# Expert stage of a two-layer decoder: a new order of DVE's and PE's sittings, the combine in two halves, gelus over two PSUM banks

## The chip, the cores and the metric

The kernel runs on one core of a Trainium2 chip. The metric is device time in microseconds (us) of one execution. A core has TensorE (PE in the profile, its weight loads PEld), VectorE (DVE), ScalarE (ACT), GpSimd (POOL) and SyncE (SP, which here only issues DMAs). Each engine runs its own list of instructions in order and meets the others through semaphores: an instruction can wait until a semaphore has reached a count, and can raise one when it is done. PE writes into PSUM, eight banks of 512 fp32 values for each of 128 partitions.

## The reference

The model is a decoder of two layers on x of 64 sequences x 128 tokens x 128 values. Each layer is attention, cross attention and a mixture of experts, and each of these six adds its result to x. The change lies in the third, the experts of the first layer:

```
h = layernorm(x) @ Wm + bm
t = h split into 8 heads of 16 values          # every head of every token is routed alone
w = softmax(t @ expert_emb)                    # 16 experts
topw, topi = top_k(w, 2)
hmid = gelu(t @ W1[e] + b1[e])  for all 16 e   # 16 -> 64
eo   = hmid @ W2[e] + b2[e]                    # 64 -> 16
comb = eo[topi[0]] * topw[0] + eo[topi[1]] * topw[1]
x    = x + (heads joined) @ Wo + bo
```

## The kernel before

The six parts are six phases, one after the other. The phase of interest is `experts_phase` (lines 834 to 1270), about 1010 to 1725 us of the span. It takes four sequences (512 tokens) in a step, 16 steps in all, and computes all 16 experts for all heads; the choice is a weight, zero for the experts that were not chosen.

A step has 32 numbered slots, `n` = 0 to 31, on PE, ACT and DVE alike. In slot n PE does `first_layer` (line 1164): two matmuls side by side, which fill banks 2n and 2n+1 (modulo five) of `hid_ps`. ACT does the two gelus of that pair (line 994), bank after bank, into `act_out`, and each raises `act_ready` by one. Four slots are a unit u (0 to 7): in slots 1 and 2 of each unit PE does `second_layer` (line 1174, four narrow matmuls at once, twice, since fp32 takes two passes) for the unit before, into the two banks of `exp_ps`, and one slot later DVE multiplies each bank by the weights (`weigh`, line 1041, into `prod`, which holds four units). A pair may be started when its banks are free: `bank_free` (line 1157) makes PE wait until gelu 2n-4 is done, which is the first gelu of the pair before the last.

Between these stand the sittings, each at a fixed slot. They share one PSUM bank, `misc`, so their order is fixed. On PE: `combine(O, 1)` at 3 (sums the products of the last four units of step O, two before this one), `route_logits` at 7, `project_out` at 13, `combine(M, 0)` at 19 (first four units of the step before, M, whose experts run in this step), `transpose_chosen` at 23, `transpose_input` of the next step at 27, `project_h` of the next step at 31. A combine has two halves of eight matmuls each: units 0 and 2 of the four, then 1 and 3. It waits once, until all four units are weighed.

On DVE: `take_h` at 0, the sum of the combine at 4, layernorm statistics at 5, `choose_top` and `key_first` at 8, `mark_first` at 12, `share_of` and `top_second` at 13, `add_y` at 15, `key_second` at 16, `mark_chosen` and `normalise` at 17, the copy into `combA` at 20, into `wT` at 24, `take_lnT` at 28. In each slot `weigh` (slots 2 and 3 of a unit) comes ahead of the sitting. So the two weighings of unit 3, in slots 18 and 19, stand behind `mark_chosen` and `normalise` of slot 17.

ACT loads its table twice in slot 12, since the softmax's exponential and the layernorm's logarithm need another table than the gelu. POOL splits h, adds the bias to x and divides the shares. SP issues the DMAs: h into `h_stack`, the weights through DRAM into `spread`.

Of the kernel before, what the change touches and what calls it, by code (L numbers as in the profile page):

```python
# [41 lines left out]
def need(eng, sem, value):  # L42

    if not isinstance(value, int) or value > 0:
        eng.wait_ge(sem, value)
# [763 lines left out]
class ExpertPhase:  # L809
# [9 lines left out]
    def live(self, s):  # L819
        return not s.static or 0 <= s.off < self.steps_n  # L820
# [13 lines left out]
def experts_phase(nc, x_sb, const, ins):  # L834
# [3 lines left out]
    with ExitStack() as ctx:  # L838
# [44 lines left out]
        def unit_of(u):  # L883

            return (0, 2, 1, 3)[u // 2], u % 2
# [10 lines left out]
        with nc.Block() as block:  # L896
# [67 lines left out]
            @block.scalar  # L964
            def _(act):
                def rstd_of(s):
                    act.wait_ge(mv_done, s.count(1, 1))
                    act.activation(logvar[:, s.ring, :], mv[:, s.ring, :, 1], ACT.Ln, bias=const["eps_ln"][:]).then_inc(logvar_done, 1)
                    act.wait_ge(logvar_done, s.count(1, 1))
                    act.activation(rstd[:, s.ring, :], logvar[:, s.ring, :], ACT.Exp, scale=-0.5).then_inc(rstd_done, 1)  # L970

                act.preload_act_table_set("natural_log_exp_and_others")
                rstd_of(Step(0, 0))
                act.wait_ge(prepared, 1)

                def step(t):
                    M = t.back(1)
                    for n in range(PAIRS):
                        u = n // 4
                        if n == 12 and (live(t) or live(t.back(-1))):  # L980
                            act.preload_act_table_set("natural_log_exp_and_others")
                            if live(t):
                                act.wait_ge(shifted_ready, t.count(1, 1))
                                need(act, chosen_ready, t.count(1, 0))
                                act.activation(expd[:], shifted[:], ACT.Exp).then_inc(expd_ready, 1)
                            if live(t.back(-1)):
                                rstd_of(t.back(-1))
                            act.preload_act_table(ACT.Gelu)
                        if live(M):
                            act.wait_ge(hid_mm, M.count(2 * PAIRS, 2 * n + 2))  # L990
                            if n % 4 == 0:
                                need(act, exp_mm, M.count(8 * UNITS, 8 * (u - 1)))
                            for k in (2 * n, 2 * n + 1):
                                act.activation(act_out[:, k % 16, :], hid_ps[:, k % HID_BANKS, :], ACT.Gelu).then_inc(act_ready, 1)  # L994

                ph.run_steps(act, step)

            @block.vector
            def _(dve):
# [41 lines left out]
                def weigh(s, u, g):  # L1041
                    jj, half = u // 2, u % 2
                    dve.wait_ge(exp_mm, s.count(8 * UNITS, 8 * u + 4 * g + 4))
                    if g == 0:
                        if u % 4 == 0:
                            dve.wait_ge(spread_in[s.ring][u // 4], s.half(128, 1))
                        need(dve, comb_mm, s.count(16, 8 if u >= 4 else 0))
                    dve.scalar_tensor_tensor(out=prod[:, u % 4, g, :], in0=exp_ps[:, g, :], scalar=b2[:, half:half + 1],  # L1048
                                             in1=spread[s.ring][:, 4 * jj + 2 * g + half, :], op0=ALU.add, op1=ALU.mult).then_inc(prod_ready, 1)

                def take_lnT(t):
                    dve.wait_ge(xnT_mm, t.count(1, 1))
                    dve.tensor_copy(lnT[:], misc[:]).then_inc(lnT_ready, 1)
# [51 lines left out]
                    dve.tensor_tensor(xs, misc[:], xs, ALU.add).then_inc(y_added, 1)  # L1105

                take_lnT(Step(0, 0))

                def step(t):
                    M, O = t.back(1), t.back(2)  # L1110
                    for n in range(PAIRS):
                        s, u = unit_before(M, n // 4)
                        if n % 4 in (2, 3) and live(s):
                            weigh(s, u, n % 4 - 2)
                        if n == 0 and live(t):
                            take_h(t)
                        if n == 4 and live(O):
                            dve.wait_ge(comb_mm, O.count(16, 16))
                            dve.wait_ge(combA_ready, O.count(1, 1))
                            need(dve, y_mm, O.count(1, 0))  # L1120
                            dve.tensor_tensor(combT[:], misc[:], combA[:], ALU.add).then_inc(comb_ready, 1)
                        if n == 5 and live(t.back(-1)):
                            stats_of(t.back(-1))
                        if n == 8 and live(t):
                            choose_top(t)
                            key_first(t)
                        if n == 12 and live(t):
                            mark_first(t)
                        if n == 13 and live(t):
                            share_of(t)  # L1130
                            top_second(t)
                        if n == 15 and live(O):
                            add_y(O)
                        if n == 16 and live(t):
                            key_second(t)
                        if n == 17 and live(t):
                            mark_chosen(t)
                        if n == 17 and live(t.back(-1)):
                            normalise(t.back(-1))
                        if n == 20 and live(M):  # L1140
                            dve.wait_ge(comb_mm, M.count(16, 8))
                            need(dve, comb_ready, M.count(1, 0))
                            dve.tensor_copy(combA[:], misc[:]).then_inc(combA_ready, 1)
                        if n == 24 and live(t):
                            dve.wait_ge(chosen_mm, t.count(1, 1))
                            need(dve, w_stored, t.count(16, 0))
                            dve.tensor_copy(wT[:], misc[:]).then_inc(wT_ready, 1)
                        if n == 28 and live(t.back(-1)):
                            take_lnT(t.back(-1))

                ph.run_steps(dve, step)
# [2 lines left out]
            def _(pe):  # L1154
# [24 lines left out]
                        pe.matmul(exp_ps[32 * i:32 * i + 32, g, :], w2[:, 4 * half + i, :], act_out[:, (8 * u + 2 * i + g) % 16, :], start=True, stop=True,  # L1179
                                  tile_position=(0, 32 * i)).then_inc(exp_mm, 1)  # L1180

                def combine(s, part):
                    pe.wait_ge(prod_ready, s.count(2 * UNITS, 8 * part + 8))
                    for half in range(2):
                        for u in (4 * part + half, 4 * part + half + 2):
                            for g in range(2):
                                j = unit_of(u)[0] + 4 * g
                                q = j // 2
                                pe.matmul(misc[32 * q:32 * q + 32, :], gather[:, j % 2, :], prod[:, u % 4, g, :], start=(half == 0), stop=(half == 1),
                                          tile_position=(0, 32 * q)).then_inc(comb_mm, 1)  # L1190

                def transpose_input(t):
                    pe.wait_ge(xn_done, t.count(1, 1))
# [39 lines left out]
                def step(t):  # L1233
                    M, O, N = t.back(1), t.back(2), t.back(-1)
                    for n in range(PAIRS):
# [4 lines left out]
                        if n % 4 in (1, 2):  # L1240
                            s, u = unit_before(M, n // 4)
                            if live(s):
                                second_layer(s, u, n % 4 - 1)
                        if n == 3 and live(O):
                            if live(t):
                                pe.wait_ge(hT_ready, t.count(1, 1))
                                pe.wait_ge(hhi_ready, t.count(1, 1))
                            elif t.static:
                                pe.wait_ge(wT_ready, ph.steps_n)
                                if not live(M):  # L1250
                                    pe.wait_ge(combA_ready, ph.steps_n)
                            combine(O, 1)
                        if n == 7 and live(t):
                            route_logits(t, O)
                        if n == 13 and live(O):
                            project_out(O, t)
                        if n == 19 and live(M):
                            if live(O):
                                pe.wait_ge(y_added, O.count(1, 1))
                            if live(t):  # L1260
                                pe.wait_ge(shifted_ready, t.count(1, 1))
                            combine(M, 0)
                        if n == 23 and live(t):
                            transpose_chosen(t, M)
                        if n == 27 and live(N):
                            transpose_input(N)
                        if n == 31 and live(N):
                            project_h(N)

                ph.run_steps(pe, step)  # L1270
# [462 lines left out]
```

## Time and profile before

| | |
|---|---|
| runs | 3529.94, 3532.6, 3532.66 us; median 3532.6 |
| profiled execution | 3535.1 us, span 3533.4 us |
| busy in the span | PE 2944.5 (83%), DVE 2160.9 (61%), ACT 1853.7 (52%), POOL 962.2 (27%) |
| mean granted TensorE clock | 0.92 of full speed |
| line 994, gelus | 1024, 617 ns each in the mean |
| line 1171, first layer | 1024 matmuls, 498 ns each |
| line 1179, second layer | 2048 matmuls, 638 ns each, four at a time |

A matmul row that is joined from several gives the time from the first start to the last end; side by side they overlap. "idle before <-releaser" is how long the engine had nothing running ahead of a row, and what ended it. "issue" means that the profile shows no wait. The granted clock is a share of TensorE's full speed, 2.4 GHz; it has two levels here, 1.0 and 0.5.

### The profile page before, as it was taken

How to read it: one execution, taken by the hardware profiler on the slowest of the kernel's cores; microseconds unless marked ns; L12 is line 12 of the kernel's file. 1: busy time of each engine (PE TensorE's matmuls, PEld its weight loads, DVE VectorE, ACT ScalarE, POOL GpSimd, SP SyncE). 2: the span in 40 equal slices, each digit the busy share in tenths (PEclk: the TensorE clock that was granted, in tenths of full speed). 3: DMA queues.
4: the chain of work that ended last, by engine and by line, in shares of the span. 5: the costliest groups of instructions: out<-in, count | busy, mean ns of one | idle time of the engine just before them, and what ended most of it. 6: DMA issues, size and time to landing. Idle time of an engine off the chain costs nothing. (4 is left out here: it accounts for less than half of the span.)

```text
span 3533.4 us, 63926 instructions
## 1 busy us (share of the span) xinstructions
PE 2944.5 (83%) x17280; PEld 1672.9 (47%) x17280; DVE 2160.9 (61%) x5015; ACT 1853.7 (52%) x3702; POOL 962.2 (27%) x1530
## 2 busy tenths in 40 slices
PE   4788768999758888888577878886999959999997
PEld 2444434555422222222144444443555538888886
DVE  4676746666456666666355655554666646666664
ACT  2343426666548888888444545453666643333332
POOL 3333323333200000000255555642343410000000
PEclk9999979999969999999778888887999979999999
DMA  4434333334245656656254454442443420000001
GB/s 90 62 54 60 56 57 83 85 83 87 56 90 114 120 118 117 119 116 122 58 66 62 61 61 61 62 58 59 85 87 85 89 58 1 1 0 0 0 0 48
DMA packets 240144, 237.58 MB, mean 67 GB/s; under 512 B 154189, under 2 KB 208463, under 8 KB 235699
## 3 DMA queue, kind: packets, MB, share of 16 engines
q1 hardware_dynamic: 197555, 170.54, 26.1%
q0 software_dynamic: 42496, 65.92, 10.8%
q8 instruction: 44, 0.72, 0.1%
q14 instruction: 49, 0.40, 0.0%
HBM read 85.43 MB, written 8.39 MB: 27 GB/s over the span
## 5 line engine op out<-in xcount | busy, mean ns | idle before, releaser
L994 ACT ACTIVATE f_act_out<-f_hid 128x512 f32<-128x512 f32 x1024 | 523.6, 617 | 143.4 <-PE f_hid L1171 140.4
L447 ACT ACTIVATE c_probs<-c_bank 120x512 f32<-120x512 f32 x512 | 288.8, 590 | 301.9 <-PE c_bank L757 298.4
L587 DVE TENSOR_REDUCE c_negmax<-c_bank 128x4 f32<-128x480 f32 x512 | 317.7, 649 | 141.5 <-PE c_bank L744 141.4
L1374 ACT ACTIVATE f_silu<-f_bank 128x512 f32<-128x512 f32 x256 | 151.7, 598 | 350.6 <-PE f_bank L1501 350.5
L1179 PE MATMUL f_exp<-f_act_out,f_w 128*32 128x512 f32 x2048 | 289.2, 638 | 1.0 <-ACT f_act_out L994 1.0
L587 DVE TENSOR_REDUCE a_negmax<-a_bank 128x4 f32<-128x512 f32 x256 | 169.5, 683 | 194.7 <-PE a_bank L744 193.5
L757 PE MATMUL a_bank<-stacks_q_blocks,stacks_k_stack 96*128 96x512 f32 (+1 forms) x512 | 245.8, 492 | 40.9 <-DVE a_probs L602 31.7
L1171 PE MATMUL f_hid<-f_h_stack,f_w 50*128 50x512 f32 x1024 | 237.3, 498 | 50.5 <-ACT f_act_out L994 50.2
L744 PE MATMUL c_bank<-stacks_k_blocks,stacks_q_hi 128*128 128x480 f32 x512 | 235.5, 462 | 49.3 <-DMA stacks_k_blocks<-c_k_parts 33.1
L1048 DVE SCALAR_TENSOR_TENSOR f_prod<-f_exp,f_b,f_spread 128x512 f32<-128x512 f32 x256 | 187.9, 749 | 134.9 <-PE f_exp L1179 120.4
L334 POOL DMA_DIRECT2D a_k_placed<-a_k_parts x256 | 187.0, 738 | 264.2 <-DVE a_k_parts L545 264.2
L1171 PEld LDWEIGHTS f_hid<-f_h_stack,f_w 50*128 50x128 f32 x1024 | 94.9, 193 | 344.4 <-ACT f_act_out L994 300.8
L1471 DVE TENSOR_TENSOR f_h<-f_bank,f_silu 128x512 f32<-128x512 f32 x256 | 174.1, 689 | 129.0 <-ACT f_silu L1374 73.2
L1508 PEld LDWEIGHTS f_bank<-f_wd,f_h 128*128 128x128 f32 x2048 | 248.0, 191 | 9.9
L330 POOL DMA_DIRECT2D stacks_k_stack<-c_k_parts x192 | 109.3, 573 | 517.7 <-PE c_bank L757 488.5
L1508 PE MATMUL f_bank<-f_wd,f_h 128*128 128x128 f32 x2048 | 248.8, 275 | 0.0
L447 ACT ACTIVATE a_probs<-a_bank 128x512 f32<-128x512 f32 x256 | 147.8, 594 | 191.6 <-PE a_bank L757 189.2
L757 PE MATMUL c_bank<-stacks_q_blocks,stacks_k_stack 97*120 97x512 f32 x512 | 225.3, 442 | 18.3 <-DMA stacks_q_blocks<-c_negmaxT 5.8
L744 PE MATMUL a_bank<-stacks_k_blocks,stacks_q_hi 128*128 128x512 f32 x256 | 147.8, 579 | 110.8 <-DMA stacks_k_blocks<-a_k_parts 91.5
L682 PE MATMUL a_bank<-a_wo,a_attended 128*128 128x128 f32 x1024 | 168.0, 316 | 56.7 <-DVE a_attended L500 56.7
L1499 PE MATMUL f_bank<-f_x_hi,f_w_hi 128*128 128x512 f32 x512 | 212.0, 414 | 0.0
L602 DVE TENSOR_TENSOR a_probs<-a_bank,const_causal 128x512 f32<-128x512 f32 x256 | 170.6, 685 | 64.4 <-PE a_bank L757 64.2
(220 smaller groups left out, 5852.7 us busy)
## 6 DMA issues: line engine op xcount, KB each, us to landing
f_spread<-f_scratch SPq DMA_DIRECT2D x256, 256.0 KB, 8.4
stacks_k_stack<-c_k_parts POOLq DMA_DIRECT2D x192, 120.0 KB, 3.2
stacks_q_blocks<-a_q_parts SPq DMA_DIRECT2D x512, 32.0 KB
stacks_q_blocks<-c_q_parts SPq DMA_DIRECT2D x512, 32.0 KB
stacks_k_stack<-a_k_parts POOLq DMA_DIRECT2D x96, 128.0 KB, 4.2
f_h_stack<-f_h_parts SPq DMA_DIRECT2D x96, 128.0 KB, 13.8
stacks_q_blocks<-a_q_parts POOLq DMA_DIRECT2D x256, 32.0 KB, 4.5
stacks_q_hi<-c_q_parts SPq DMA_DIRECT2D x64, 128.0 KB
```

Of the source, the lines that this page charges most:

```text
L334: pool.dma_start(raw_words(k_placed[at:at + 8, r, :]), rows_of(k_parts, r, part, j)).then_inc(k_in_pool[r], 16)
L447: act.activation(probs[:keys, n, :], scoreT_ps[n % 2][:keys, :], ACT.Exp, scale=scale).then_inc(probs_ready, 1)
L587: dve.tensor_reduce(out=negmax[:, B.ring, :].rearrange("p (j q) -> p j q", j=4)[:, :, g * G + b], in_=score_ps[n % 2][:, 0:4 * keys].rearr ...
L744: pe.matmul(score_ps[n % 2][:, 0:4 * keys], head(q_hi[B.ring][:], g, b, SEQ), heads4(k_blocks[B.ring][:], g, b, keys), start=True, stop=Tr ...
L757: pe.matmul(scoreT_ps[n % 2][:keys, :], head(k_stack[C.ring][0:rows], g, b, keys), heads4(q_blocks[C.ring][0:rows], g, b, SEQ), start=True ...
L994: act.activation(act_out[:, k % 16, :], hid_ps[:, k % HID_BANKS, :], ACT.Gelu).then_inc(act_ready, 1)
L1048: dve.scalar_tensor_tensor(out=prod[:, u % 4, g, :], in0=exp_ps[:, g, :], scalar=b2[:, half:half + 1], in1=spread[s.ring][:, 4 * jj + 2 * ...
L1171: pe.matmul(hid_ps[:, (2 * n + g) % HID_BANKS, :], w1[at:at + ROWS, 128 * c:128 * c + 128], h_stack[s.ring][at:at + ROWS, row, :], start=T ...
L1179: pe.matmul(exp_ps[32 * i:32 * i + 32, g, :], w2[:, 4 * half + i, :], act_out[:, (8 * u + 2 * i + g) % 16, :], start=True, stop=True, tile ...
L1471: dve.tensor_tensor(h[:, n % 4, :], u_ps[n % 2][:], silu[:, n % 2, :], ALU.mult).then_inc(h_ready, 1)
L1499: pe.matmul(ps[:], w_hi[:, col:col + 128], x_h, start=True, stop=False)
L1508: last = pe.matmul(y_ps[e % 2][:, b * EMB:(b + 1) * EMB], h[:, 2 * (e % 2) + c, b * SEQ:(b + 1) * SEQ], wd[:, e, c, :], start=(c == 0), st ...
```

## The change

- ACT: where the two banks of a pair lie side by side, one gelu takes both (1024 values for each partition) and raises `act_ready` by two at its end. Where the pair is banks 4 and 0, which is so for n = 2, 7, 12, 17, 22 and 27, there are two gelus as before.
- PE: `combine` takes a half. Each half waits for its own units only. The halves of `combine(O, 1)` stand at slots 0 and 4, those of `combine(M, 0)` at 17 and 20. `transpose_input` moves from 27 to 26, `project_h` from 31 to 29.
- DVE: `take_h` moves from slot 0 to slot 30 of the step before, `mark_chosen` from 17 to 19 (behind the weighing of unit 3), `normalise` from 17 to 24, the combine's sum from 4 to 5, `combA` from 20 to 21, `take_lnT` from 28 to 27. `weigh` waits for the half of the combine that reads its buffer.

```diff
-                            for k in (2 * n, 2 * n + 1):
-                                act.activation(act_out[:, k % 16, :], hid_ps[:, k % HID_BANKS, :], ACT.Gelu).then_inc(act_ready, 1)
+                            bank, slot = 2 * n % HID_BANKS, 2 * n % 16
+                            if bank + 1 < HID_BANKS:
+                                act.activation(act_out[:, slot:slot + 2, :], hid_ps[:, bank:bank + 2, :], ACT.Gelu).then_inc(act_ready, 2)
+                            else:
+                                act.activation(act_out[:, slot, :], hid_ps[:, bank, :], ACT.Gelu).then_inc(act_ready, 1)
+                                act.activation(act_out[:, slot + 1, :], hid_ps[:, 0, :], ACT.Gelu).then_inc(act_ready, 1)
...
-                        need(dve, comb_mm, s.count(16, 8 if u >= 4 else 0))
+                        need(dve, comb_mm, s.count(16, (8 if u >= 4 else 0) + (4 if u % 2 else 0) - 4))
...
                 take_lnT(Step(0, 0))
+                take_h(Step(0, 0))
...
-                        if n == 0 and live(t):
-                            take_h(t)
-                        if n == 4 and live(O):
+                        if n == 30 and live(t.back(-1)):
+                            take_h(t.back(-1))
+                        if n == 5 and live(O):
...
-                        if n == 17 and live(t):
+                        if n == 19 and live(t):
                             mark_chosen(t)
-                        if n == 17 and live(t.back(-1)):
+                        if n == 24 and live(t.back(-1)):
                             normalise(t.back(-1))
-                        if n == 20 and live(M):
+                        if n == 21 and live(M):
...
-                        if n == 28 and live(t.back(-1)):
+                        if n == 27 and live(t.back(-1)):
                             take_lnT(t.back(-1))
...
-                def combine(s, part):
-                    pe.wait_ge(prod_ready, s.count(2 * UNITS, 8 * part + 8))
-                    for half in range(2):
-                        for u in (4 * part + half, 4 * part + half + 2):
+                def combine(s, part, half):
+                    pe.wait_ge(prod_ready, s.count(2 * UNITS, 8 * part + 2 * half + 6))
+                    for u in (4 * part + half, 4 * part + half + 2):
...
-                        if n == 3 and live(O):
+                        if n == 0 and live(O):
...
-                            combine(O, 1)
+                            combine(O, 1, 0)
+                        if n == 4 and live(O):
+                            combine(O, 1, 1)
...
-                        if n == 19 and live(M):
+                        if n == 17 and live(M):
...
-                            combine(M, 0)
+                            combine(M, 0, 0)
+                        if n == 20 and live(M):
+                            combine(M, 0, 1)
...
-                        if n == 27 and live(N):
+                        if n == 26 and live(N):
                             transpose_input(N)
-                        if n == 31 and live(N):
+                        if n == 29 and live(N):
                             project_h(N)
```

## Rows read from the trace of the kernel before

**Rows 1.** Stretch of 14 steps: busy us (instructions) by engine, granted clock, DMA

```profile
1060.50:1684.90 624.40, 548.83 (x3516) 174.53 (x3514) 399.42 (x689) 510.98 (x970) 50.13 (x42) 0.94 0.61 119
```

**Rows 2.** PE groups, same stretch: shapes xcount | busy us, mean ns | idle before, releaser

```profile
L1179 PE MATMUL f_exp<-f_act_out,f_w 128*32 128x512 f32 x1808 | 253.2, 633 | 0.0
L1171 PE MATMUL f_hid<-f_h_stack,f_w 50*128 50x512 f32 x902 | 206.7, 492 | 43.2 <-ACT f_act_out L994 42.9
...
L1189 PE MATMUL f_misc<-f_prod,f_gather 128*32 128x512 f32 x448 | 65.4, 710 | 32.4 <-DVE f_prod L1048 32.4
```

**Rows 3.** ACT in order of time (start, length, line): two steps' first gelus, one table change

```profile
1060.53 4.16 ACT L994 ACTIVATE f_act_out<-f_hid 128x512 f32<-128x512 f32 x8 [0.41 <-PE f_hid L1171]
...
1297.65 1.28 ACT L981 ACT_TABLE_LOAD   x1
...
1301.32 8.07 ACT L994 ACTIVATE f_act_out<-f_hid 128x512 f32<-128x512 f32 x16
...
1684.92 1.08 ACT L994 ACTIVATE f_act_out<-f_hid 128x512 f32<-128x512 f32 x2 [0.33 <-PE f_hid L1171]
```

**Rows 4.** PE in order of time: slots 0 to 4 of one step

```profile
1282.35 0.74 PE L1171 MATMUL f_hid<-f_h_stack,f_w 50*128 50x512 f32 x4
1283.02 1.06 PE L1179 MATMUL f_exp<-f_act_out,f_w 128*32 128x512 f32 x8
1284.02 0.49 PE L1171 MATMUL f_hid<-f_h_stack,f_w 50*128 50x512 f32 x2
1284.44 1.06 PE L1179 MATMUL f_exp<-f_act_out,f_w 128*32 128x512 f32 x8
...
1286.46 1.92 PE L1189 MATMUL f_misc<-f_prod,f_gather 128*32 128x512 f32 x16 [0.53 <-DVE f_prod L1048]
1288.31 0.73 PE L1171 MATMUL f_hid<-f_h_stack,f_w 50*128 50x512 f32 x4
```

**Rows 5.** PE in order of time: slots 11 to 19 of the same step

```profile
1295.98 0.73 PE L1171 MATMUL f_hid<-f_h_stack,f_w 50*128 50x512 f32 x4
1297.20 0.50 PE L1171 MATMUL f_hid<-f_h_stack,f_w 50*128 50x512 f32 x2 [0.49 <-ACT f_act_out L994]
...
1298.62 1.16 PE L1217 MATMUL f_misc<-f_wo,f_combT 128*128 128x128 f32 x8
1301.97 0.49 PE L1171 MATMUL f_hid<-f_h_stack,f_w 50*128 50x512 f32 x2 [2.19 <-ACT f_act_out L994]
...
1304.90 0.49 PE L1171 MATMUL f_hid<-f_h_stack,f_w 50*128 50x512 f32 x2 [0.49 <-ACT f_act_out L994]
...
1311.35 3.49 PE L1189 MATMUL f_misc<-f_prod,f_gather 128*32 128x512 f32 x16 [3.12 <-DVE f_prod L1048]
```

**Rows 6.** DVE in order of time, ahead of that combine

```profile
1306.81 0.69 DVE L1095 TENSOR_TENSOR f_second<-f_keyed,f_top 128x512 f32<-128x512 f32 x1
...
1308.87 1.11 DVE L1017 TENSOR_SCALAR f_xn<-x_sb,f_mv,f_rstd 128x128 f32 x4
1309.90 1.40 DVE L1048 SCALAR_TENSOR_TENSOR f_prod<-f_exp,f_b,f_spread 128x512 f32<-128x512 f32 x2
```

**Rows 7.** PE in order of time: a transpose and a projection

```profile
1277.20 0.66 PE L1196 MATMUL f_misc<-const_ident,f_xn 128*128 128x128 f32 x4
...
1281.29 0.30 PEld L1201 LDWEIGHTS f_misc<-f_lnT,f_wm 128*128 128x128 f32 x2 [0.24 <-issue]
```

**Rows 8.** ACT: the gelu (ns min/median/max), and the widest form (xcount | busy us, mean ns)

```profile
L994 ACT ACTIVATE f_act_out<-f_hid x1024: 590/604/743, 1011.6 to 1718.9; 128x512 f32<-128x512 f32 x171
...
L421 ACT ACTIVATE stacks_q_hi<-a_q_placed 32x1024 fp32r<-32x1024 f32 x32 | 33.4, 1043 | 5.0 <-DMA a_q_placed<-a_q_parts 4.9
```

**Rows 9.** Stretches, as in rows 1: behind pauses of PE, and one pause itself

```profile
1126.90:1137.00 10.10, 9.37 (x40) 1.89 (x40) 7.05 (x14) 5.36 (x11) 0.00 (x0) 0.50 0.01 2
1311.20:1314.50 3.30, 3.15 (x16) 0.59 (x16) 0.10 (x1) 0.00 (x0) 0.00 (x0) 0.50 0.00 0
1348.70:1355.50 6.80, 6.62 (x26) 1.55 (x26) 6.66 (x13) 4.85 (x10) 0.00 (x0) 0.50 0.07 8
1077.50:1081.50 4.00, 1.84 (x12) 0.53 (x12) 3.86 (x6) 3.97 (x8) 1.06 (x1) 1.00 1.03 128
```

More of the change, by code:

```diff
@@ L1180, in second_layer @@
                                   tile_position=(0, 32 * i)).then_inc(exp_mm, 1)
-                def combine(s, part):
-                    pe.wait_ge(prod_ready, s.count(2 * UNITS, 8 * part + 8))
-                    for half in range(2):
-                        for u in (4 * part + half, 4 * part + half + 2):
[L1186 to L1190, printed above, removed]
+                def combine(s, part, half):
+                    pe.wait_ge(prod_ready, s.count(2 * UNITS, 8 * part + 2 * half + 6))
+                    for u in (4 * part + half, 4 * part + half + 2):
+                        for g in range(2):
+                            j = unit_of(u)[0] + 4 * g
+                            q = j // 2
+                            pe.matmul(misc[32 * q:32 * q + 32, :], gather[:, j % 2, :], prod[:, u % 4, g, :], start=(half == 0), stop=(half == 1),
+                                      tile_position=(0, 32 * q)).then_inc(comb_mm, 1)
                 def transpose_input(t):
```

## The prediction

> **What bounds the kernel now.** I read the page's groups first and saw that the change touches one phase only, the expert stage; then its engines by stretch, then PE's groups and what they wait for, and last single steps in order of time.
>
> From the first gelu of the second step with experts at 1060.53 to that of the last at 1684.92 there are 14 equal steps [rows 3], 624.4 / 14 = 44.6 us each. In this stretch no engine is full: PE 549 of 624 us, ACT 511, DVE 399, and TensorE's granted clock averages 0.94 [rows 1]. PE waits 43.2 us for gelus and 32.4 us for the products that the combines sum [rows 2], 3.1 and 2.3 us for each step.
>
> PE's work in a step at full clock comes from starts. Two first layers in a row take 0.67, a second layer with the first layer behind it 1.42 (1283.02 to 1284.44), and a unit has two of these: 0.67 + 2 x 1.42 = 3.51 us [rows 4]. Sittings, each its row's length less some 0.07 by which neighbours overlap: a combine 1.85, logits and output projection 1.09 each, two transposes 0.59 each, projection of h 1.06 [rows 4, 5, 7]. 8 x 3.51 + 3.70 + 2.18 + 1.18 + 1.06 = 36.2 us.
>
> The other 8.4 us have two places. At the table change ACT does no gelu from 1297.65 to 1301.32, and PE waits 0.49 and then 2.19 us [rows 3, 5]. At the combine of slot 19 PE waits 3.12 us for DVE, which does `mark_chosen` (1306.81 to 1308.87), `normalise` (to 1309.90) and only then the two weighings of unit 3; the combine starts 0.05 us behind them [rows 5, 6]. That wait is followed by half clock: the combine's row takes 3.49 us where the one of slot 3 took 1.92 [rows 4, 5].
>
> The granted clock falls to half once in each of the 14 steps: in seven behind the table pause, in the other seven behind the combine's wait, in turn for most of the stretch. The first kind lasts 6.8 us (10.1 us once), the second 3.3 [rows 9]. The first kind costs little today: PE works slowly while DVE's list sets when the combine may start. The second costs the 1.6 us by which that combine is longer. So with the clock up all the time a step would still take some 43.5 us: DVE's order is what the change has to beat.
>
> **The change part by part.**
>
> *Weighing ahead of marking, combine in halves.* Today's wait at slot 19 goes. The products of units 0 and 2 are long there at slot 17: no wait for the first half. The second half needs the weighing that follows the last second layer. In slot 3 a combine starts 2.02 us behind the start of that second layer (1284.44 to 1286.46) [rows 4]. In the new slots 0, 4 and 20 two first layers lie between, so PE arrives 1.00 + 0.33 + 0.42 = 1.75 us behind it and waits 0.27. Three such waits are 0.8 us, against 0.53 + 3.12 in a step with the clock up. Two halves cost about 0.05 more each than a whole, 0.1 a step. What is late next is PE itself.
>
> What moves behind it: `mark_chosen` (2.06) and `normalise` (1.03) now run while PE does units 4 and 5. Marking ends about three slots ahead of `transpose_chosen` by these lengths, `normalise` two slots ahead of `transpose_input`: free, and the weights leave for DRAM no later in the step than now, so SP's list keeps its place. `take_h` (two instructions, about 1.4) now stands between the two weighings of unit 6, behind `project_h`; slot 0's half waits for both. By the starts above it ends about when the second weighing could begin: I take 0. If it is late by one weighing, 0.75 us a step. POOL's split starts earlier, and SP issues h only after the spread DMAs either way. `weigh` now waits for the half that reads its buffer, which ended slots before: nothing is queued behind it.
>
> *Gelus over two banks.* No two-bank gelu is in the trace. Nearest rows: 0.604 us for 512 values, and another function over 1024 values on 32 partitions 1.043 [rows 8]. I take 1.04; the bounds are 0.95 (twice the 0.50 at which 16 gelus follow each other in 8.07 us, less a little [rows 3]) and 1.21 (two full ones).
>
> For ACT this saves 0.05 to 0.1 us a pair, up to 2.6 a step with 26 pairs, but ACT bounds only slots 12 to 17. For PE it is a loss: the pair before the last is released at its end, not after its first half. Where PE waits for a gelu the spacing over two slots is 1.22 today (1295.98 to 1297.20) [rows 5]; it becomes 1.22 - 0.60 + 1.04 = 1.66 (1.57 to 1.83). Two first layers in a row take 0.67, so PE waits wherever nothing stands in that place. Halves of the combine (0, 4, 20) and logits (7) fill it. The rest: slot 13 waits 0.49 + 0.44 = 0.93, and the table pause, which begins where it did, shrinks by as much to 1.75, sum 2.68 as now; behind it slots 16 and 17 wait 0.8 (today 3.1 - 2.7 = 0.4, and slot 17 comes 0.35 later); slot 25, with `transpose_chosen` ahead, 1.66 - 0.67 - 0.59 = 0.40; slot 29, from which `transpose_input` has moved away, 1.22 - 0.67 = 0.55 (its pair is split). Sum 4.4 us a step, against 3.1.
>
> The Trainium skill (ScalarE: Activation LUTs, What ACT_TABLE_LOAD costs) says that an activation with immediate operands takes 186 ns + 0.833 ns a value and that back-to-back ones overlap by about 93 ns; by it two banks take about 1.04 us, an estimate that agrees, and a pair saves 93 ns, 2.4 us of ACT a step, which would count only if ACT were the bound.
>
> *Sum.* PE's work 36.2, halves 0.1, gelu waits 4.4, DVE waits 0.8, and 0.3 that today's step leaves over (44.6 - 36.2 - 3.1 - 2.3 less 2.7 for the clock: 0.06 x 624.4 = 37.5 us lost in 14 steps [rows 1]): 41.8, say 41.9 us with the clock up.
>
> *The clock.* One long pause is left, 1.75 us at the table. A stretch of 6.8 us at half loses 3.4, of which 0.9 or so fall on slots where PE waits for ACT anyway: 2.4 or 2.5 a step, and now it counts, since no DVE list hides it. Today's pause was followed by half clock in 7 of 14 steps; behind the one around 1077.5 to 1081.5 the clock stayed up [rows 9]. A shorter pause speaks for fewer, the longer waits behind it for more, so I keep half: 1.2 us, and a step takes 43.1. Bounds: none, 41.9; all, 44.3.
>
> 14 x (44.6 - 43.1) = 21 us. The last step has experts but no routing, and there the two-bank gelus cost about 0.4 us in some five units without a sitting: +2. The first step is slow for its own reasons: 0. The profiled execution goes from 3535.1 to 3516; it lies 2.5 above the median of the runs, so 3514.
>
> **Rivals.**
>
> 1. *The clock stays up*, because the one pause left is shorter: 14 x 2.7 - 2 = 36 us less, 3497. For it: seven of today's pauses of 2.19 us did not bring it down. Against: today these were the steps in which the combine's wait brought it down soon after.
>
> 2. *Half clock behind every table pause*: 44.3 a step, 14 x 0.3 - 2 = 2 us less, 3530. The wait removed is paid back by the clock. For it: the clock fell once in every step today, wherever the wait was.
>
> 3. *Slower: the clock stays low longer behind the pause*, since the two-bank gelus put waits of PE behind it (0.8 us in slots 16 and 17). Once today it stayed at half for 10.1 us [rows 9]; that loses 5.1 - 0.9 = 4.2, a step takes 46.1, 14 x 1.5 + 2 = 23 us more, 3556. It decides once the clock costs over 3.2 us a step in the mean, about four such steps in five; at nine in ten, 45.7, it is 3550. The Trainium skill (TensorE: Matmul & The Clock Gate, A second HAM failure mode: psum-queue depth-cycling) states that small pauses between groups of matmuls, made by cycling through PSUM banks, let the clock swing between its levels. This trace agrees only that the clock falls behind pauses of 2 to 3 us [rows 5, 9].
>
> 4. *The change doesn't do what it says*: the second half still waits for DVE, because `top_second` ends late behind the exponential. `key_second` ended at 1306.81, ahead of the second layer whose product is weighed, so there is little room for it: 44 to 45 us a step, 3525 to 3540. It goes with rival 2.
>
> **How the numbers follow.** Forecast 0.37, at 3514 (3504 to 3524 as its own range); rival 1 0.18; rivals 2 and 4 0.25; rival 3 0.20. A difference under 0.2%, 7 us, can't be told from none here. Faster: forecast, rival 1 and a little of rival 2, 0.57; same: the rest of 2 and 4, 0.23; slower 0.20. The range leaves out rival 3's worse two thirds (0.13) and the lower end of rival 1 (0.06): 3496 to 3543. The gelu's bounds, 1.57 to 1.83, move the sum by -0.3 to +0.5 us a step, -4 to +7 us, and a late `take_h` by 10; both lie within it.
>
> **What would show it.** In the changed profile: the combine's wait for products under 1 us a step (now 2.3); two-bank gelus at 1.04 us; PE's wait for gelus up from 3.1 to 4.4 a step, with new ones at slots 25 and 29; the table pause at 1.75; and half clock only behind it. The forecast is wrong where the two-bank gelus take 1.2 or more, where slot 0's half waits for `take_h`, or where the granted clock of the 14 steps falls below 0.90, and right in its step and wrong in size where it is 0.99 or above.

## The result, and the profile after

Forecast 3514 us (3496 to 3543), faster. Measured 3543.3 us against 3533.75 before, medians of 12 runs each: ratio 1.0029, 95% interval 1.0019 to 1.0039. It is slower by 0.3%: at the upper end of the range, and on the wrong side of the kernel before. The profiled execution took 3538.9 us.

The stretch of 14 steps and its PE groups after the change (columns as in rows 1 and 2):

```profile
1060.50:1684.90 624.40, 560.88 (x3475) 173.88 (x3472) 394.09 (x684) 492.73 (x598) 47.58 (x40) 0.92 0.59 116
```

```profile
L1184 PE MATMUL f_exp<-f_act_out,f_w 128*32 128x512 f32 x1787 | 256.4, 647 | 0.0
L1176 PE MATMUL f_hid<-f_h_stack,f_w 50*128 50x512 f32 x890 | 213.9, 508 | 52.4 <-ACT f_act_out L997 30.0 <-ACT f_act_out L995 21.9
L1193 PE MATMUL f_misc<-f_prod,f_gather 128*32 128x512 f32 x440 | 69.1, 705 | 11.1 <-DVE f_prod L1052 11.1
```

PE's wait for products fell from 32.4 to 11.1 us, its wait for gelus rose from 43.2 to 52.4 and ACT's busy time fell by 18 [rows 1, 2]. The granted clock went down instead of up, from 0.94 to 0.92.

One step in order of time on PE, slot 0 to slot 0 (1104.71 to 1149.53, 44.82 us), and on DVE the weighing of unit 3 ahead of the marking:

```profile
1104.71 0.73 PE L1176 MATMUL f_hid<-f_h_stack,f_w 50*128 50x512 f32 x4
1105.73 1.07 PE L1193 MATMUL f_misc<-f_prod,f_gather 128*32 128x512 f32 x8 [0.29 <-DVE f_prod L1052]
...
1115.90 0.49 PE L1176 MATMUL f_hid<-f_h_stack,f_w 50*128 50x512 f32 x2 [0.79 <-ACT f_act_out L995]
...
1120.17 0.50 PE L1176 MATMUL f_hid<-f_h_stack,f_w 50*128 50x512 f32 x2 [1.70 <-ACT f_act_out L997]
...
1124.14 1.93 PE L1184 MATMUL f_exp<-f_act_out,f_w 128*32 128x512 f32 x8
1125.84 1.93 PE L1193 MATMUL f_misc<-f_prod,f_gather 128*32 128x512 f32 x8
...
1130.56 1.07 PE L1193 MATMUL f_misc<-f_prod,f_gather 128*32 128x512 f32 x8 [0.30 <-DVE f_prod L1052]
...
1136.10 0.50 PE L1176 MATMUL f_hid<-f_h_stack,f_w 50*128 50x512 f32 x2 [0.19 <-ACT f_act_out L995]
...
1140.76 0.49 PE L1176 MATMUL f_hid<-f_h_stack,f_w 50*128 50x512 f32 x2 [0.48 <-ACT f_act_out L997]
...
1149.53 0.73 PE L1176 MATMUL f_hid<-f_h_stack,f_w 50*128 50x512 f32 x4
```

```profile
1129.75 0.75 DVE L1052 SCALAR_TENSOR_TENSOR f_prod<-f_exp,f_b,f_spread 128x512 f32<-128x512 f32 x1 [2.79 <-PE f_exp L1184]
1130.42 0.68 DVE L1099 TENSOR_TENSOR f_second<-f_keyed,f_top 128x512 f32<-128x512 f32 x1
```

The 3.12 us ahead of the combine [rows 5] are 0.30 now. Behind the table pause of 1.70 us the second layer takes 1.93 us instead of 1.07: half clock, and no longer hidden by a wait for DVE. Two falls and then two steps as stretches:

```profile
1121.90:1128.70 6.80, 6.37 (x28) 1.65 (x30) 3.80 (x6) 3.53 (x6) 0.00 (x0) 0.50 0.02 5
1255.00:1265.20 10.20, 9.42 (x42) 2.06 (x40) 5.01 (x7) 5.95 (x8) 0.33 (x1) 0.50 0.12 15
1062.30:1104.70 42.40, 37.61 (x254) 12.05 (x250) 28.41 (x50) 35.29 (x44) 3.57 (x3) 1.00 0.63 122
1104.70:1149.50 44.80, 40.37 (x254) 12.56 (x250) 28.50 (x50) 35.39 (x44) 3.58 (x3) 0.92 0.60 120
```

Only the first of the 14 steps kept the clock up. In the other 13 it fell behind the table pause, ten times for 6.8 us (44.8 a step) and three times for 10.2 (46.4).

The logits' matmuls measure a step in every kernel: 14 steps, first and last start, less 0.9 us inside the last group, over 13. Before, then after:

```profile
L1209 PE MATMUL f_misc<-f_emb,f_hT x112: 275/275/377, 1069.5 to 1647.7; 128*128 128x128 f32 x112
```

```profile
L1213 PE MATMUL f_misc<-f_emb,f_hT x112: 275/275/377, 1067.6 to 1653.6; 128*128 128x128 f32 x112
```

44.41 and 45.01 us: 13 x 0.6 = 8 us. The last gelus agree, 5.7 us later than before (1724.6 against 1718.9 [rows 8]), since the steps begin 1.9 us earlier:

```profile
L995 ACT ACTIVATE f_act_out<-f_hid x416: 1016/1023/1072, 1011.6 to 1724.6; 128x1024 f32<-128x1024 f32 x139
```

The two profiled executions differ by 3.8 us in all, the medians by 9.6; what the medians have beyond the traces is not explained here.

### The profile page after: what moved, and what is told of

It is laid out like the page before. It is cut to its first block and busy times, and to the rows that moved or that the text cites. A ratio compares the mean times of both kernels' runs of the same rounds, so it can differ in the third digit from the quotient of the medians.

```text
span 3537.2 us, 63877 instructions
## 1 busy us (share of the span) xinstructions
PE 2955.9 (84%) x17280; PEld 1671.7 (47%) x17280; DVE 2159.1 (61%) x5015; ACT 1838.2 (52%) x3286; POOL 960.1 (27%) x1530
## 5 line engine op out<-in xcount | busy, mean ns | idle before, releaser
L995 ACT ACTIVATE f_act_out<-f_hid 128x1024 f32<-128x1024 f32 x416 | 410.0, 1026 | 134.0 <-PE f_hid L1176 122.9
L1176 PE MATMUL f_hid<-f_h_stack,f_w 50*128 50x512 f32 x1024 | 246.9, 510 | 62.7 <-ACT f_act_out L997 33.7
```

What stands on the lines that cost most here:

```text
L995: act.activation(act_out[:, slot:slot + 2, :], hid_ps[:, bank:bank + 2, :], ACT.Gelu).then_inc(act_ready, 2)
L1176: pe.matmul(hid_ps[:, (2 * n + g) % HID_BANKS, :], w1[at:at + ROWS, 128 * c:128 * c + 128], h_stack[s.ring][at:at + ROWS, row, :], start=T ...
```

## The experiments

Theory C: the new order works, and the fall of the clock behind the table pause takes its gain. Rival W: the two-bank gelus' waits do. Ratios are to the kernel before, run beside it. For each kernel the same stretch of time is shown (columns as in rows 1; a faster kernel ends its 14 steps inside it), then its logits' matmuls, in some a table pause in order of time. The text behind gives the mean step by the logits, and in how many of the 14 steps the granted clock fell.

Behind the stage all kernels run the same code, and yet the time from the stage's last instruction to the end is 1803 to 1815 us in the twelve traces. Some 10 us between two kernels can therefore lie outside the stage; the step tells what happens in it.

**Filling the pause** (`e1_fill`; where the projection is done three times below, it is `range(3)`). The output projection is repeated in place:

```diff
+                    for again in range(2):
                         for b in range(GF):
                             last = pe.matmul(misc[...], combT[...], wo[:], start=True, stop=True)
```

> The changed kernel, with the output projection of slot 13 done twice (same operands, same result, one more 1.09 us of PE work in the pause in which PE waits for the table change; the pause of 1.70 us becomes about 0.6). Theory C (the clock ate the gain: 13 of the 14 pauses were followed by half clock, 44.5 us a step against 42.4 in the one step where the clock stayed up): the granted clock of the 14 steps goes from 0.92 to 0.98 or more, a step takes 42.4 us, 30 us less than the changed kernel's 3543: 3513, ratio to before 0.994. Rival W (the waits that the two-bank gelus put in slots 13 to 29 cost the gain, or keep the clock low by themselves): the clock still falls in most steps, and the time stays at 3543, ratio 1.003, or rises where the added 1.09 us is not hidden.

The stretch of `e1_fill`:

```profile
1060.50:1684.90 624.40, 568.08 (x3794) 189.83 (x3790) 405.48 (x701) 517.14 (x628) 50.06 (x42) 0.99 0.63 123
```

The logits' matmuls:

```profile
L1213 PE MATMUL f_misc<-f_emb,f_hT x112: 275/275/377, 1071.0 to 1625.9; 128*128 128x128 f32 x112
```

A table pause, from PE in order of time:

```profile
1211.21 0.50 PE L1176 MATMUL f_hid<-f_h_stack,f_w 50*128 50x512 f32 x2 [0.80 <-ACT f_act_out L997]
```

Ratio 0.9934 (0.9918 to 0.9951), 3511.3 us. Step 42.62, one fall. More work, and 32 us less than the changed kernel: theory C, as forecast. The pause is 0.80, not 0.6: the repeat adds 0.90.

**Filling it in the kernel before** (`e4_before_fill`, the same edit there).

> The kernel before, with the output projection of slot 13 done twice in the table pause, nothing else. Theory C with DVE's list as the bound of before: the half clock behind the table pause goes, but it cost nothing there; the combine of slot 19 now waits 3.1 us for DVE in every step and is followed by half clock in every step: 45.0 us a step instead of 44.6, 3535 to 3542, ratio 1.000 to 1.003. Rival (the clock alone was the loss, DVE's order was not): the clock stays up in about half of the steps or more and the time falls by 10 us or more, ratio 0.997 or less.

The stretch of `e4_before_fill`:

```profile
1060.50:1684.90 624.40, 554.70 (x3552) 184.31 (x3544) 393.50 (x680) 498.10 (x945) 47.51 (x40) 0.93 0.59 115
```

The logits' matmuls:

```profile
L1209 PE MATMUL f_misc<-f_emb,f_hT x112: 275/275/377, 1065.0 to 1656.9; 128*128 128x128 f32 x112
```

A table pause, from PE in order of time:

```profile
1347.94 0.49 PE L1171 MATMUL f_hid<-f_h_stack,f_w 50*128 50x512 f32 x2 [1.29 <-ACT f_act_out L994]
```

Ratio 1.0042 (1.0026 to 1.0059); step 45.46, 14 falls. The sign is as forecast and the size is over it: the clock still falls behind the 1.29 us that are left of the pause in four steps, and in the other ten behind the combine's wait. In four of these ten it stays low for 6.8 us instead of 3.3 [rows 9], and the step takes 46.2 us. Filling alone gains nothing while DVE sets the combine.

**One-bank gelus** (`e2_single`; the gelu's lines as before, all else changed), and the same with the projection twice (`e3_single_fill`) and three times (`e8_single_fill3`).

> The changed kernel with the gelus of before (one bank each), all moves of DVE and PE kept. Theory C: the waits that the two-bank gelus add go (about 0.4 to 0.8 us a step, mostly in slots 15 to 25), but the table pause is 2.19 instead of 1.70 and the clock still falls behind it in nearly every step: 44.0 to 44.4 us a step, 3533 to 3541, ratio 1.000 to 1.002. Rival W: the two-bank gelus are what made the change slower; without them the clock stays up in half of the steps or more and the gain of the new order appears: 42.0 to 43.2 a step, 3505 to 3522, ratio 0.992 to 0.997.

> The changed kernel with one-bank gelus and the output projection done twice in the table pause (2.19 becomes 1.1 us). Theory C: clock up, the step is 36.2 of PE work and 5.7 of waits, 42.0 us: 3505, ratio 0.992, faster than the same with two-bank gelus by 0.4 us a step or 6 us. Rival W for the gelus: faster than it by 20 us or more, since only without them the clock stays up.

> The changed kernel with one-bank gelus and the output projection done three times, so that the table pause of 2.19 us is full. Theory C: no half clock in the 14 steps, 41.6 us each (as the first four steps of the twice-done one), the expert stage 700 us, against 693 for the two DVE moves alone with the same filling: what halves and moved sittings cost with the clock up is 0.6 us a step. 3498 to 3505, ratio 0.990 to 0.992. Rival: the clock still falls in part of the steps, stage 710 us or more.

The stretch of `e2_single`:

```profile
1060.50:1684.90 624.40, 564.35 (x3550) 174.30 (x3544) 398.35 (x690) 520.16 (x978) 47.54 (x40) 0.93 0.61 120
```

The logits' matmuls:

```profile
L1209 PE MATMUL f_misc<-f_emb,f_hT x112: 275/275/377, 1068.1 to 1645.1; 128*128 128x128 f32 x112
```

A table pause, from PE in order of time:

```profile
1299.30 0.49 PE L1172 MATMUL f_hid<-f_h_stack,f_w 50*128 50x512 f32 x2 [2.19 <-ACT f_act_out L994]
```

`e3_single_fill`, its first four steps and those behind them:

```profile
1062.00:1240.00 178.00, 163.10 (x1115) 55.45 (x1108) 121.98 (x218) 157.00 (x296) 14.31 (x12) 1.00 0.66 131
1244.00:1606.00 362.00, 334.55 (x2092) 107.49 (x2094) 231.67 (x406) 297.47 (x562) 28.60 (x24) 0.92 0.59 116
```

The logits' matmuls:

```profile
L1209 PE MATMUL f_misc<-f_emb,f_hT x112: 275/275/377, 1065.8 to 1632.5; 128*128 128x128 f32 x112
```

Two table pauses, in a step without a fall and in one with it:

```profile
1117.51 0.49 PE L1172 MATMUL f_hid<-f_h_stack,f_w 50*128 50x512 f32 x2 [1.29 <-ACT f_act_out L994]
...
1286.69 0.49 PE L1172 MATMUL f_hid<-f_h_stack,f_w 50*128 50x512 f32 x2 [1.29 <-ACT f_act_out L994]
```

The stretch of `e8_single_fill3`:

```profile
1060.50:1684.90 624.40, 581.36 (x3999) 205.01 (x3992) 410.13 (x706) 543.02 (x1024) 47.58 (x40) 1.00 0.62 122
```

The logits' matmuls:

```profile
L1209 PE MATMUL f_misc<-f_emb,f_hT x112: 275/275/377, 1066.2 to 1608.2; 128*128 128x128 f32 x112
```

What is left of a table pause, from PE in order of time:

```profile
1284.50 0.49 PE L1172 MATMUL f_hid<-f_h_stack,f_w 50*128 50x512 f32 x2 [0.40 <-ACT f_act_out L994]
```

Ratios 0.9982 (0.9972 to 0.9993), 0.9945 (0.9925 to 0.9965), 0.9893 (0.9874 to 0.9913). The first: step 44.32, as theory C has it (the time, 3527 us, is 6 under its range), and 13 falls as with the two-bank gelus. These therefore cost 16 us by medians (3543.3 less 3527.3), 0.7 a step, with the number of falls unchanged: rival W is right in part, since their waits cost time, and wrong in that they bring the falls.

The second missed its forecast of 3505 (median 3518.7). The clock stayed up in its first four steps and then fell in nine in a row, behind the same pause of 1.29 us; its runs spread from 3494 to 3528. It was to be 6 us faster than `e1_fill` and is 7 us slower.

The third has no fall and 41.62 a step, as forecast. With the clock up, two-bank gelus cost 42.4 - 41.6 = 0.8 us a step.

**Parts alone in the kernel before**: the two-bank gelus (`e5_double_alone`), and two moves on DVE (`e6_order`):

```diff
-                        if n == 17 and live(t):
+                        if n == 19 and live(t):
                             mark_chosen(t)
-                        if n == 17 and live(t.back(-1)):
+                        if n == 24 and live(t.back(-1)):
                             normalise(t.back(-1))
```

then these two with the projection three times (`e7_order_fill3`).

> The kernel before with the two-bank gelus alone. Theory (PE pays for them): slot 25 waits 0.2 to 0.4 us more and slots 16 and 17 some, while DVE's list still sets the combine of slot 19 and the clock falls once a step as before: 44.6 to 44.9 us a step, 3535 to 3541, ratio 1.001 to 1.003. Rival (ACT's shorter work, 0.05 to 0.1 us a pair, reaches the end): 10 us or more less, ratio 0.997 or less.

> The kernel before with two moves on DVE alone: mark_chosen from slot 17 to 19 and normalise from 17 to 24; whole combines at 3 and 19, one-bank gelus. Theory: the combine's wait at slot 19 falls from 3.1 to about 0.5 us; with the clock up a step is 40.9 us (the stretches of before from logits to logits with that wait replaced), less than the 41.6 of the full change with one-bank gelus, since transpose_input keeps slot 27 and fills it; the clock falls behind the table pause of 2.19 us in most steps: 43.2 to 44.4 a step, 3516 to 3532, ratio 0.995 to 1.000. Rival (the halves and the later sittings carry the gain): the wait moves to slot 3 and 19 as a whole and the step stays at 44.4 or above, ratio 1.000 or more.

> The two moves on DVE alone, and the output projection of slot 13 done three times, so that the table pause of 2.19 us is full. Theory: no half clock in the 14 steps, 40.9 to 41.2 us a step against 44.4 before: 45 to 49 us less, 3483 to 3487, ratio 0.987; it beats both kernels. Rival (the short pause of 0.49 us ahead and the light work behind it are enough to bring the clock down): as without the filling, ratio 0.995 or more.

The stretch of `e5_double_alone`:

```profile
1060.50:1684.90 624.40, 559.86 (x3498) 176.16 (x3496) 399.80 (x687) 491.29 (x601) 50.14 (x42) 0.93 0.60 117
```

The logits' matmuls:

```profile
L1213 PE MATMUL f_misc<-f_emb,f_hT x112: 275/275/377, 1070.5 to 1651.4; 128*128 128x128 f32 x112
```

The stretch of `e6_order`:

```profile
1060.50:1684.90 624.40, 560.73 (x3728) 180.39 (x3720) 412.29 (x706) 538.28 (x1025) 49.27 (x42) 0.97 0.62 123
```

The logits' matmuls:

```profile
L1209 PE MATMUL f_misc<-f_emb,f_hT x112: 275/275/377, 1067.6 to 1614.3; 128*128 128x128 f32 x112
```

A table pause, from PE in order of time:

```profile
1333.99 0.49 PE L1171 MATMUL f_hid<-f_h_stack,f_w 50*128 50x512 f32 x2 [2.18 <-ACT f_act_out L994]
```

The stretch of `e7_order_fill3`:

```profile
1060.50:1684.90 624.40, 578.93 (x4010) 208.35 (x4008) 414.98 (x709) 538.36 (x1026) 51.37 (x44) 1.00 0.63 123
```

The logits' matmuls:

```profile
L1209 PE MATMUL f_misc<-f_emb,f_hT x112: 275/275/377, 1068.1 to 1602.6; 128*128 128x128 f32 x112
```

The gelus alone are slower, 1.0016 (1.0007 to 1.0025), step 44.62, 14 falls, as forecast.

The two moves alone give 0.9903 (0.9887 to 0.9918), 3499.5 us: a step is 41.02 with the clock up, 41.98 in the mean, four falls where I expected most steps.

With the pause filled to 0.40 us the ratio is 0.9883 (0.9865 to 0.9901): no fall and 41.05 a step, as forecast, but 3496 us where I had 3483 to 3487. In the profiled execution the time from the first gelu to the last is 48 us shorter than before, and the whole 40; the rest is lost ahead of it and behind it. By medians the filling cannot be told from none.

**Work where there is no pause** (`e9_logits_twice`: the logits of slot 7 done twice in the changed kernel).

> The changed kernel with the logits of slot 7 done twice: the same 1.09 us of work as the repeated output projection, but where PE does not pause. Theory C (what counts is that the table pause is full): the clock falls behind the pause as before, and the step is longer by most of 1.09: 45.6 to 46.1 us, 3553 to 3560, ratio 1.006 to 1.008. Rival L (the clock goes by how much PE works in a step, wherever): the clock stays up in most steps, 43.5 us, 3520 to 3530, ratio 1.000 or less.

The stretch of `e9_logits_twice`:

```profile
1060.50:1684.90 624.40, 559.31 (x3571) 183.04 (x3570) 393.90 (x684) 489.26 (x594) 50.12 (x42) 0.95 0.60 117
```

The logits' matmuls:

```profile
L1214 PE MATMUL f_misc<-f_emb,f_hT x224: 275/275/377, 1072.7 to 1663.5; 128*128 128x128 f32 x112
```

Ratio 1.0027 (1.0018 to 1.0037), step 45.3 (its last group of logits is 1.8 us long); nine falls instead of 13. Neither forecast came out clean: the added work does not help as the same work in the pause does, yet four falls went.

**The sitting back** (`e10_single_t27`: one-bank gelus, `transpose_input` at slot 27, `take_lnT` at 28).

> The changed kernel with one-bank gelus, and transpose_input back at slot 27 (take_lnT at 28), where it fills the place in which slot 29 waits 0.49 us for a gelu. With the clock up a step is 41.61 - 0.5 = 41.1 us, as long as that of the two DVE moves alone (41.02). Theory S (what repeats is the step's length: steps near 41.0 keep the clock up once it is up, while a step with the fall, 43.9 to 44.4, repeats the fall): most steps at 41.1, the expert stage 704 to 712 us, 3495 to 3507, ratio 0.989 to 0.993. Rival H (the halves of the combine keep the clock low, whatever the length): the fall in each step stays, 44 us a step, the stage 725 to 731 us, 3522 to 3528, ratio 0.997 to 0.999.

The stretch of `e10_single_t27`:

```profile
1060.50:1684.90 624.40, 560.53 (x3736) 178.66 (x3734) 411.72 (x707) 542.95 (x1022) 48.29 (x41) 0.98 0.62 122
```

The logits' matmuls:

```profile
L1209 PE MATMUL f_misc<-f_emb,f_hT x112: 275/275/377, 1065.5 to 1608.7; 128*128 128x128 f32 x112
```

A table pause, from PE in order of time:

```profile
1327.55 0.49 PE L1172 MATMUL f_hid<-f_h_stack,f_w 50*128 50x512 f32 x2 [2.18 <-ACT f_act_out L994]
```

One of its falls, by the starts of the logits in three steps in a row (43.89 us with the fall, then 41.08):

```profile
1232.43 1.16 PE L1209 MATMUL f_misc<-f_emb,f_hT 128*128 128x128 f32 x8
...
1276.32 1.16 PE L1209 MATMUL f_misc<-f_emb,f_hT 128*128 128x128 f32 x8
...
1317.40 1.16 PE L1209 MATMUL f_misc<-f_emb,f_hT 128*128 128x128 f32 x8
```

Ratio 0.9887 (0.9867 to 0.9907), 3490.0 us: it beats both kernels with no work added, and cannot be told from `e6_order`, `e7_order_fill3` and `e8_single_fill3`, whose intervals overlap with its own. 41.07 with the clock up, three falls, each followed by a step without one. Rival H is out: the halves are in this kernel, and the clock stays up in 11 steps.

## Why the prediction was wrong

The waits came nearly as worked out (forecast in brackets): 0.29 and 0.30 ahead of the combine's halves (0.27), 0.79 at slot 13 (0.93), 1.70 at the table (1.75), 0.48 at slot 29 (0.55), 0.19 at slot 25 (0.40). Those for gelus are 52.4 / 14 = 3.7 us a step (4.4). The two-bank gelu takes 1.02 us (1.04).

The undisturbed step is 42.4 us (41.9). PE is busy for 37.6 of it and idle for 4.8, where the sum had 36.6 and 5.2: PE's own work was put 1 us too low and its waits 0.4 too high. The price of a fall is 2.4 us (2.4 or 2.5), of a long one 4.0 (4.2).

The step that failed is "so I keep half: 1.2 us". The clock fell in 13 of 14 steps, three times long: (10 x 2.4 + 3 x 4.0) / 14 = 2.6 us. 42.4 + 2.6 = 45.0, the measured 45.01, where I had 43.1. It is rival 2 in nearly every step, with some of rival 3. `e1_fill` shows that the falls are what the change lost: with the pause at 0.80 us 12 of the 13 go and the time comes to 3511, where I had 3514 for half the falls.

I had read "7 of 14 steps" as a property of the pause. In the other seven steps the clock had fallen too, behind the combine's wait [rows 9]; that wait was taken away, and in the changed kernel the clock fell at the pause in these steps as well. The reading that a fall at the table costs nothing before holds: the combine starts 19.5 us behind the logits in a step without such a fall (1311.35 [rows 5]) and in one with it, where the wait for DVE is 0.58 us instead of 3.12. In the kernel before:

```profile
1291.82 1.16 PE L1209 MATMUL f_misc<-f_emb,f_hT 128*128 128x128 f32 x8
...
1336.98 1.16 PE L1209 MATMUL f_misc<-f_emb,f_hT 128*128 128x128 f32 x8
...
1356.44 1.92 PE L1189 MATMUL f_misc<-f_prod,f_gather 128*32 128x512 f32 x16 [0.58 <-DVE f_prod L1048]
```

The second miss is the sum of the parts. I charged the two-bank gelus and the moved `transpose_input` with their waits, some 0.8 and 0.5 us a step, but did not see that the two DVE moves alone gain most: 36 us by medians, without falls in ten of 14 steps. The rest of the change gives that back and more, in two places. The two-bank gelus are 16 us of it, as above. The other is the move of `transpose_input` and `take_lnT` by one slot: between `e2_single` and `e10_single_t27` nothing else differs, and the ratio goes from 0.9982 to 0.9887, some 34 us. Of these 0.5 us a step, 7 in all, is the wait at slot 29; the rest is ten falls of the clock. The halves and the other moves cost nothing that these runs show (41.07 against 41.02 a step).

Open: what decides whether the same pause of 2.18 or 2.19 us brings a fall in 13 steps (`e2_single`) or in three (`e10_single_t27`). The falls cost what the change lost, but the length of the pause alone does not bring them: a sitting that moved by one slot, 26 to 27, far from the pause, took ten of them away. In `e2_single` a fall is followed by the next one, in `e10_single_t27` by a step without one. Theory S of `e10_single_t27`, that a step's length decides, is not borne out at its lower edge: the steps with a fall there took 43.7 to 43.9 us, and none repeated it.

## What to carry to other kernels

Price each part of a compound change alone, with the clock up, and then ask where the longest pause of TensorE is once the old one has gone: a fall of the clock that another engine's list hid is paid in full if it is still there when that list is shortened (here in 13 of 14 steps of the changed kernel, in four after the two DVE moves alone). Count falls for each step over all causes, not for each cause. A wider instruction that frees its buffers at its end can cost the producer more than it saves the consumer; and a sitting is free only in a slot where its engine would have waited.

## What the runs showed of the hardware

The granted clock fell to half behind short pauses of PE, and not by their length alone. Behind a pause at the table of 0.40 us it fell in none of the 14 steps (`e7_order_fill3`, `e8_single_fill3`), behind 0.80 us in one (`e1_fill`). Behind 1.29 us it fell in none of the first four steps and in each of the nine behind them (`e3_single_fill`), behind 1.70 us in 9 to 13 steps (`e9_logits_twice`, `e5_double_alone`, the changed kernel), and behind 2.18 or 2.19 us in 3 to 13 (`e10_single_t27`, `e6_order`, `e2_single`).

Repeating the same matmuls in that pause made the changed kernel 32 us faster, and the kernel before slower (ratio 1.0042).
